# Attention scores with one head per 32-row group of TensorE, instead of one masked head over the whole array

## The edit

Each head of a group gets 32 contraction rows of its own: 24 for the three terms, two for the negated maximum, six for coarse steps of the causal mask. Products `mx` and `sc` contract over 24 to 32 rows and come in pairs of heads, to two PSUM banks. The fine part of the mask is added by products of 32 rows. The DMAs `gh`, `gl`, `qx` are replaced by products with 0/1 matrices (`sq`: a pattern of mask steps and the two parts, added in PSUM), which ScalarE copies to the tiles (`ea`). The query tile per head (`qs[P, GROUPS, HG, TQ]`) becomes one per group. The rotation of the second half of the keys goes from VectorE to GpSimd (`rq`, `ra`, `w1`), but for its swap of rows, a shuffle on VectorE as before. The matrices and patterns are built on GpSimd and ScalarE. Warm-up products go from 14 to 32 in three places, and eight products of zeros (`fl`) are added into the bank of the values. Score blocks are packed so that each exponential has 448 or 512 columns of two banks (40 instructions instead of 48); `pT` has four buffers instead of three. All orders are new.

```diff
-WARM_UP = 14
+WARM_UP = (25, 4, 3)
-NPT = 3
+NPT = 4
+MAX_BANKS = [[(0, 0, 2 * P), (2, CHUNK, 2 * P)], [(1, 0, CHUNK)], [(2, 0, CHUNK)], [(3, 0, CHUNK)], [(3, CHUNK, CHUNK)]]
+SUM_BANKS = [(0,), (1,), (2, 7), (3, 6), (4, 5)]
...
-        qc = sb("qc", [P, GROUPS, TQ], F32R)
-        qs = sb("qs", [P, GROUPS, HG, TQ], F32R)
+        qs = sb("qs", [P, GROUPS, TQ], F32R)
         ks = sb("ks", [P, GROUPS, T], F32R)
...
-                elif kind in ("gh", "gl"):
-                    w.wait_ge(done[made], rank(made, u))
-                    for t, term in enumerate(TERMS):
-                        if term[u > 0] == part:
-                            sp.dma_start(dst, parts_f32[:, u, part, :]).then_inc(rows_loaded[u], 16)
...
+                elif kind == "sq":
+                    t_.matmul(single(task), ident_r[:, :], rows, start=True, stop=False)
+                    w.wait_ge(done["c0"], rank("c0", u))
+                    t_.matmul(single(task), sel[:, 2 * side, gr, :], parts[:, u, 0, :], start=False, stop=False)
+                    w.wait_ge(done[second_part(u)[0]], rank(*second_part(u)))
+                    t_.matmul(single(task), sel[:, 2 * side + 1, gr, :], parts[:, u, 1, :], start=False, stop=True)\
+                        .then_inc(out_sem, 1)
...
+                elif kind == "ea":
+                    a_.activation(dst, single(("sq", u, gr)), ACT.Copy).then_inc(out_sem, 1)
...
                 elif kind == "mx":
-                    for m, a in enumerate(heads):
-                        ins = t_.matmul(bank[:, b, s * wd:(s + 1) * wd], qs[:, h, a, i * P:(i + 1) * P],
-                                        ks[:, h, k0:k0 + wd], start=s == 0, stop=not diag and s == per - 1,
+                        for slot, a in enumerate(unit_heads(half)):
+                            r = slice(ROWS * a, ROWS * a + (ROWS if on_diagonal(block) else TERM_ROWS))
+                            ins = t_.matmul(bank[:, slot, at:at + wd], qs[r, h, i * P:(i + 1) * P],
+                                            ks[r, h, k0:k0 + wd], start=at == 0, stop=False, skip_group_check=True)
...
+                            for q in range(STEPS):
+                                for slot, a in enumerate(unit_heads(half)):
+                                    ins = t_.matmul(cols, steps_ident[r, 96 - ROWS * q:96 + P - ROWS * q],
+                                                    seen[:, :, ROWS * own:ROWS * (own + 1)], start=False, stop=True,
...
                 elif kind == "sc":
-                        t_.matmul(cols[:, m // per, m % per, :], ks[:, gr, kt * P:(kt + 1) * P],
-                                  qs[:, gr, a, OWN * kt:TQ], start=m % per == 0, stop=False, skip_group_check=True)
-                        ins = t_.matmul(cols[:, m // per, m % per, 0:OWN], mask, ident_own[:, 0:OWN],
-                                        start=False, stop=True, skip_group_check=True)
+                        for slot, a in enumerate(unit_heads(half)):
+                            r = slice(ROWS * a, ROWS * a + SUM_ROWS)
+                            ins = t_.matmul(bank[:, slot, at:at + TQ - OWN * kt], ks[r, gr, kt * P:(kt + 1) * P],
+                                            qs[r, gr, OWN * kt:TQ], start=at == 0, stop=False,
+                                            skip_group_check=True)
...
+                        for part in range(OWN // ROWS):
+                            for slot, a in enumerate(unit_heads(half)):
+                                ins = t_.matmul(bank[:, slot, at + ROWS * part:at + ROWS * (part + 1)],
+                                                rows[r, :], ident_own[r, r], start=False, stop=True,
+                                                skip_group_check=True)
...
+                elif kind == "fl":
+                    t_.matmul(ybank[:, :], zero_cols[:, 0:P], zero_cols[:, :], start=first, stop=first,
+                              skip_group_check=True).then_inc(out_sem, 1)
```

More of the change, by code:

```diff
@@ L54 @@
 KN = KQ + NQ
+ROWS = 32
+TERM_ROWS = DH * len(TERMS)
+SUM_ROWS = TERM_ROWS + 2
+STEPS = OWN // 32 * SPLIT
 SWAP = [p ^ GROUPS for p in range(32)]
@@ L66, with unit_heads, on_diagonal, sum_blocks @@
 NSIM = 4
[L69 to L91, removed]
+MAX_BANKS = [[(0, 0, 2 * P), (2, CHUNK, 2 * P)], [(1, 0, CHUNK)], [(2, 0, CHUNK)], [(3, 0, CHUNK)], [(3, CHUNK, CHUNK)]]
+SUM_BANKS = [(0,), (1,), (2, 7), (3, 6), (4, 5)]
+def unit_heads(half):
+    return range(2 * half, 2 * half + 2)
+def on_diagonal(block):
+    i, k0, wd = block
+    return k0 + wd == 2 * P * (i + 1)
+def sum_blocks(m):
+    blocks, at = [], 0
+    for kt in SUM_BANKS[m]:
+        blocks.append((kt, at))
+        at += TQ - OWN * kt
+    return blocks, at
 def parse(text):
@@ L138 @@
[L138 to L141, removed]
+z0 vy st.0 st.1 xv.0 xv.1 rp.1 sw.1 rv.1 rp.0 sw.0 rv.0 v1.1 v1.0 tp.0 sw.2 tp.1 bs.0 mr.0.5 mr.0.3 mr.0.6 mr.0.7
@@ L320, in single, with sum_cols @@
             return banks[:, k, :]
[L322 to L328, removed]
+        def sum_cols(task):
+            gr, m, half = task[1:]
+            return pair(task)[:, :, 0:sum_blocks(m)[1]]
         done = {k: sem(f"{name}_done") for k, name in KINDS.items()}
         LOADS = ("x0", "x1", "wqkv", "rope0", "rope1", "consts", "simw", "ffn_in", "biases", "masks", "ffn_out",
-                 "own", "rows")
+                 "own")
         loaded = {k: sem(f"{k}_loaded") for k in LOADS}
[L334 to L337, removed]
+        mask_moved_loaded = sem("mask_moved_loaded")
         negmax_loaded = [sem(f"negmax_loaded_{h}") for h in range(GROUPS)]
@@ L356, in rank, with wait_rows, load @@
             return RANK[task]
-        def wait_queries(w, group, heads):
-            if group:
-                w.wait_ge(queries_moved, 16 * queries_dmas)
-            else:
-                for a in heads:
-                    w.wait_ge(done[QUERIES[0, a]], rank(QUERIES[0, a], 0, a))
+        def wait_rows(w, group, *chunks):
+            for u in (0, *(1 + c for c in chunks)):
+                w.wait_ge(done["ea"], rank("ea", u, group))
+        def load(engine, k):
+            name = LOADS[k]
+            dst = {"x0": xin[:, 0:TPC, :], "x1": xin[:, TPC:NT, :], "wqkv": wqkv[:, :, :],
+                   "rope0": cs[:, :, 0:CHUNK], "rope1": cs[:, :, CHUNK:T], "consts": consts[:, :],
+                   "simw": simw[:, :], "ffn_in": ffn_in[:, :, :], "biases": biases[:, :],
+                   "masks": masks[:, :], "ffn_out": ffn_out[:, :, :], "own": res[:, :, :]}[name]
+            engine.dma_start(dst, dram[name]).then_inc(loaded[name], 16)
         @block.sync
@@ L413, in _ @@
+                    load(sp, n[0])
+                elif kind == "lm":
+                    for r in range(0, P, ROWS):
+                        sp.dma_start(mask_moved[r:r + ROWS, :], dram["masks"][r ^ ROWS:(r ^ ROWS) + ROWS, 0:P])\
+                            .then_inc(mask_moved_loaded, 16)
                 elif kind == "nr":
@@ L455, in _ @@
                     g.tensor_tensor(rstd[:, s], vareps[:, s], half_neg[:, s], ALU.pow).then_inc(out_sem, 1)
+                elif kind == "rq":
+                    u, = n
+                    w.wait_ge(done["qc"], rank("qc", u))
+                    w.wait_ge(loaded["rope1"], 16)
+                    g.tensor_tensor(tAB[:, u, :, :], qk_row[:, :].unsqueeze(1).to_broadcast([P, 2, CHUNK]),
+                                    cs[:, :, (u - 1) * CHUNK:u * CHUNK], ALU.mult).then_inc(out_sem, 1)
+                elif kind == "ra":
+                    u, = n
+                    w.wait_ge(done["rq"], rank("rq", u))
+                    w.wait_ge(done["sw"], rank("sw", u))
+                    g.tensor_tensor(tAB[:, u, 0, :], tAB[:, u, 0, :], swapped[u], ALU.add).then_inc(out_sem, 1)
+                elif kind == "w1":
+                    u, = n
+                    w.wait_ge(done["c0"], rank("c0", u))
+                    g.tensor_tensor(parts[:, u, 1, :], tAB[:, u, 0, :], parts[:, u, 0, :].bitcast(F32), ALU.subtract)\
+                        .then_inc(out_sem, 1)
                 elif kind == "xo":
@@ L462, in _ @@
                                   [:, :, 0, :]).then_inc(out_sem, 1)
-                elif kind == "qz":
-                    g.memset(qs[:, 1:GROUPS, :, :].bitcast(F32), 0.0).then_inc(out_sem, 1)
+                elif kind == "sz":
+                    g.memset(sel[:, :, :, :].bitcast(F32), 0.0).then_inc(out_sem, 1)
+                elif kind == "iz":
+                    g.memset(steps_ident[:, :], 0.0).then_inc(out_sem, 1)
+                elif kind == "iw":
+                    w.wait_ge(done["iz"], rank("iz"))
+                    w.wait_ge(done["e8"], rank("e8"))
+                    g.tensor_copy(steps_ident[:, 96:96 + ROWS], row_sums[:, 2, :]).then_inc(out_sem, 1)
+                elif kind == "e8":
+                    w.wait_ge(loaded["consts"], 16)
+                    cols = ident.rearrange("p (s a r) -> p s a r", s=2, a=2)
```

(157 more changed lines are left out.)

191 lines of the change are left out of this document (87 added, 104 removed), and 26 rows, old and new, of the table KINDS.

## The program it belongs to

```python
x = L0_attn_x                       # (4, 1024, 128)
xn = _layernorm(x, axis=-1)
x = x + attn(xn, Wqkv, Wproj) + ffn(xn, ...)
# attn
Q, K = _apply_rope(Q, cos, sin), _apply_rope(K, cos, sin)
scores = jnp.einsum('bhqd,bhkd->bhqk', Q, K) / math.sqrt(Dh)
scores = jnp.where(causal, scores, jnp.finfo(scores.dtype).min)
y = jnp.einsum('bhqk,bhkd->bhqd', jax.nn.softmax(scores, axis=-1), V)
# ffn
sc, ix = jax.lax.top_k(sim, KPH)    # 8 of 64, twice, then 8 of the 64 sums
w = jax.nn.silu(w) * jax.nn.softmax(scores, axis=-1)
mlp = (jax.nn.silu(xn @ Wg + bg) * (xn @ Wu + bu)) @ Wd + bd
```

## Where the time went without the edit

| | |
|---|---|
| time, median of 3 runs | 145.78 us (145.23 to 145.93) |
| span of the profiled execution, slowest core | 144.0 us (cores: 140.5 to 144.0) |
| mean granted TensorE clock, die 0 and die 1 | 0.949 and 0.952 |
| busy, TensorE products | 126.5 us (88%), 908 instructions |
| busy, TensorE weight loads | 74.4 us (52%) |
| busy, VectorE | 96.0 us (67%), 190 instructions |
| busy, ScalarE | 72.0 us (50%), 116 instructions |
| busy, GpSimd | 60.8 us (42%), 79 instructions |
| chain that ended last | TensorE 56%, VectorE 25%, DMA 11%, issue 4% |
| DMA | 8.64 MB in 4471 packets, of which 4.33 MB read from HBM |

### One profiled run, no edit

One profiled execution on the slowest core, in us unless ns is written; L12 is line 12 of the kernel. 1 busy time (PEld: TensorE's weight loads), 2 busy tenths in 40 slices (PEclk: granted clock), 3 DMA queues, 4 the chain that ended last, 5 costly groups with the idle time before them and its releaser, 6 DMA issues.

```text
span 144.0 us, 2368 instructions; the slowest of 8 cores (140.5 to 144.0 us)
## 1 busy us (share of the span) xinstructions
PE 126.5 (88%) x908; PEld 74.4 (52%) x908; DVE 96.0 (67%) x190; ACT 72.0 (50%) x116; POOL 60.8 (42%) x79
## 2 busy tenths in 40 slices
PE   6611999990699999999999999999999999999990
PEld 2210656540355567555574554456554485458780
DVE  0589199740869699999958899998999712110021
ACT  3001135850614482096376685764588757755140
POOL 8949200380410457079931399883039740000000
PEclk9965599999569999999999999999999999999999
DMA  4999299999995610000000000000000000000001
GB/s 119 145 314 315 57 201 159 127 126 127 127 226 109 106 17 2 2 5 0 5 0 9 0 0 0 5 0 2 2 5 2 0 5 5 0 0 5 0 0 73
DMA packets 4471, 8.64 MB, mean 60 GB/s; under 512 B 636, under 2 KB 1276, under 8 KB 4460
## 3 DMA queue, kind: packets, MB, share of 16 engines
q1 hardware_dynamic: 4460, 8.50, 30.8%
HBM read 4.33 MB, written 0.26 MB: 32 GB/s over the span
## 4 chain that ended last, share of the span: by engine, by line
PE 56%; DVE 25%; DMA 11%; issue 4%; ACT 1%; POOL 1%; SPq 1%; DVEq 0%; ACTq 0%
PE banks L923 14%; PE banks L894 13%; PE ybank L946 9%; DVE pmax L750 9%; DMA qc<-parts 7%; DVE wsum L786 6%; PE banks L981 6%; DMA pT<-in_x 4%; PE banks L905 4%; PE banks L879 3%; PE banks L927 2%; DVE pT L714 2%; PE banks L962 1%; PE banks L856 1%; PE banks L954 1%
## 5 line engine op out<-in xcount | busy, mean ns | idle before, releaser
L750 DVE TENSOR_REDUCE pmax<-banks 128x2 f32<-128x1024 f32 (+1 forms) x40 | 47.8, 1220 | 6.7 <-PE banks L905 3.4
L601 ACT ACTIVATE pT<-banks 128x1024 f32<-128x1024 f32 (+5 forms) x48 | 37.8, 812 | 24.7 <-PE banks L927 21.9
L894 PE MATMUL banks<-ks,qs 128*128 128x512 f32 (+1 forms) x96 | 30.3, 419 | 5.0 <-DVE qs L742 4.6
L923 PE MATMUL banks<-qs,ks 128*128 128x512 f32 (+7 forms) x128 | 30.8, 345 | 0.5 <-DVE pmax L750 0.4
L923 PEld LDWEIGHTS banks<-qs,ks 128*128 128x128 f32 x128 | 18.1, 189 | 14.3 <-issue 10.4
L512 POOL TENSOR_TENSOR ssum<-sim 128x512 f32<-128x512 f32 x16 | 18.7, 1172 | 16.1 <-ACT sim L625 10.4
L946 PE MATMUL ybank<-pT,vaug 128*32 128x512 f32 (+7 forms) x256 | 21.9, 417 | 0.0
L894 PEld LDWEIGHTS banks<-ks,qs 128*128 128x128 f32 x96 | 15.4, 199 | 11.5 <-issue 9.3
L786 DVE SCALAR_TENSOR_TENSOR wsum<-ssum,best,wsum 128x512 f32<-128x512 f32 x16 | 16.9, 1063 | 0.1
L525 POOL TENSOR_TENSOR coef<-coef,wsum 128x512 f32<-128x512 f32 x8 | 11.7, 1458 | 9.9 <-DVE wsum L786 9.7
L879 PE MATMUL banks<-xnT,ffn_in 128*128 128x512 f32 x24 | 13.3, 651 | 0.0
(11 more groups left out here) (84 smaller groups left out, 147.6 us busy)
## 6 DMA issues: line engine op xcount, KB each, us to landing
ks<-parts SPq DMA_DIRECT2D x6, 256.0 KB, 7.7
pT<-in_rope SPq DMA_DIRECT2D x2, 512.0 KB, 7.6
ffn_in<-in_ffn_in SPq DMA_DIRECT2D x1, 768.0 KB, 10.4
qc<-parts SPq DMA_DIRECT2D x3, 256.0 KB, 9.3
ffn_out<-in_ffn_out SPq DMA_DIRECT2D x1, 640.0 KB, 12.7
qs<-qc SPq DMA_DIRECT2D x12, 48.0 KB
pT<-in_x SPq DMA_DIRECT2D x2, 256.0 KB, 4.5
ks<-gT SPq DMA_DIRECT2D x1, 512.0 KB, 4.5
```

Of the source, the lines that this page charges most:

```text
L601: a_.activation(dst.rearrange("p (b c) t -> p b c t", b=cols.shape[1]), cols, ACT.Exp, scale=SCALE)\
L750: v.tensor_reduce(dst.rearrange("p (b s) -> p b s", b=2), pair(("mx", h, k)).rearrange("p b (s w) -> p b s w", w=wd), axis=AX.X, op=ALU.ma ...
L894: ins = t_.matmul(bank[:, b, s * wd:(s + 1) * wd], qs[:, h, a, i * P:(i + 1) * P], ks[:, h, k0:k0 + wd], start=s == 0, stop=not diag and s ...
L923: t_.matmul(cols[:, m // per, m % per, :], ks[:, gr, kt * P:(kt + 1) * P], qs[:, gr, a, OWN * kt:TQ], start=m % per == 0, stop=False, skip ...
```

## On the chip

Run time went down by 18.1%.

The kernel takes 119.34 us (median of 4 runs, 118.84 to 119.58) against 145.56 us before (median of 4 runs); the ratio is 0.8187, 95% interval 0.815 to 0.8224.

What follows compares the result with a forecast made beforehand. Row transfers bound the kernel until 37 us, then TensorE with VectorE nearly full, TensorE alone in the tail; VectorE becomes the middle's limit. Gains of 8, 4 and 5 sum to 17 us: 145.8 falls to 129, range 120 to 141.

Steps and rivals of the forecast that it cites:

- the middle: First to last maximum: VectorE, its 40 maxima unchanged, becomes the limit; its idle tenth gives 4 us.
- the end: The tail, TensorE-bound for 24 us: cheaper score products give about 5 us.
- row groups overlap: Score products: two heads on separate 32-row groups can overlap, scores at half their cost, about 30 us saved.
- its two prices: Score products before: 350 ns with 512 columns, 150 with 64; about 130 ns of each is unhidden weight load.
- what the overlap costs: On TensorE: 512 small mask products instead of 224, about 10 us more, and 36 moving products, 12.6 us.
- the first piece: Up to the first maximum: products replace transfers, first group's rows cost about 2 us instead of 9.45; net 8 us earlier.
- its idle tenth: VectorE's idle share between first and last maximum, taken as all that could be won there: 4 us.
- The other side: Row groups do not overlap: mask products add 20 us, moving products 12, against 8 gained; near 160 us; slower 0.11.

## Looking back

### Why the prediction was too slow

**Main cause.** The forecast expected 17 us: 8 at the start, 4 in the middle, 5 at the end. The three pieces gave 12.1, 8.5 and 6.0. The gain is TensorE's: pairs of heads that run side by side in separate row groups. With the whole array used by every score and mask product, and orders, zero products and moving products as in the changed kernel, the time was 142.9 us at a granted clock of 0.987 to 1.000; with row groups it is 119.3 us. That is 23.5 of the 26.2 us, and TensorE's busy time differs by nearly the same amount, 23.7 us. It is the running side by side and not the smaller number of rows: with both heads of a pair on the same 32 rows a score product of 512 columns took 350 ns of busy time while the clock still stood at 1.00, as it does over 128 rows, against 233 ns for the same products in the changed kernel. The parts do not add up to the whole: the earlier rows, worth 8.9 us of a first maximum that came 12.1 us earlier, are bought with 16.0 us of extra moving products on TensorE. This would explain why undoing the row groups alone almost gives the old time; it is reckoned from these figures, and no run shows it by itself.

**Right: row groups overlap.** The forecast took it from the value products and halved the scores, 30 us saved; measured 26.2 us (61.1 to 34.9). A score product of 512 columns fell from 350 to 219 ns, not to half. That about 130 ns of a product's price is weight load, as the forecast had it (its two prices, 350 and 150 ns, give 121), no run shows. The Trainium skill, TensorEngine Tiling (Array Packing), Key Properties, says that different tiles can load weights and multiply in parallel; the trace agrees, at a factor of 1.6 for products of 512 columns and 1.75 over all score products.

**About right, in part by luck: what the overlap costs.** Mask products were put at 10 us more; 26.5 us of busy time against 20.3 before is 6.2 us. The moving products were put at 12.6 us and took 16.0. The two misses nearly cancel: 22.6 us forecast, 22.2 measured.

**Mis-sized: the first piece.** The first maximum was to come 8 us earlier and came 12.1 earlier. The replaced transfer gave 8.9 us; another 3.2 us came from rows that were ready earlier (23.4 instead of 26.6 us), for which the sum had no term. The change lists what stands behind most of it: before, VectorE rotated the second half of the keys from 23.25 to 25.96 us, ahead of the last piece of the queries, and this work went to GpSimd. That is read from the trace; no run put it back alone.

**Failed: the middle.** The forecast said that VectorE becomes the limit between the first and the last maximum, and that only its idle tenth could be won, 4 us. The stretch gave 8.5 us, and it is TensorE that limits it: it is recorded as busy for 64.47 of 64.70 us, and the chain of waits runs over it for 57.6 us and over VectorE for 6.4, against 50.4 and 20.7 of 73.2 us before. With the whole array used by every score and mask product the same stretch took 17.6 us more, and VectorE stood idle before its maxima for 21.4 us instead of 4.1. VectorE is nearly full, too, but its work was not fixed, as the forecast took it. Its idle time there fell by only 2.9 us; its work fell by 5.6 us, as the new orders, which the diff lists, put some of it behind the last maximum, where it had been mostly idle. Of the sixteen steps that keep the experts' weights (`kp`) fourteen stood ahead of the last maximum, now eleven do, and they take 9.8 us of the stretch instead of 14.8. No run put the old orders back, so what the orders alone are worth stays open. The 4 us themselves had no working: a tenth of the 72 us is 7.

**Right: the end.** 5 us forecast from cheaper scores, 6.0 measured; with the whole array used by every score and mask product 5.6 of them were gone.

**Missing: the clock.** The forecast had no term for it. The gain depends on the eight products of zeros: without them, and with nothing else changed, the kernel took 140.9 us, because in every execution two to four of the eight cores fell to half clock for a part of the time (mean clock 0.77 to 0.89). The Trainium skill, TensorE: Matmul & The Clock Gate, "What's actually happening", says that the clock gate follows how busy the engine has been recently. Here the record of busy time doesn't tell the cores apart: on a core whose clock fell (at about 53 us) and on one whose clock stayed, TensorE was busy for 15.5 of the 16 us from 40 to 56, and the missing 0.50 us was the same wait for a maximum.

**The other side.** The forecast's strongest way to a loss was that row groups don't overlap, and it put that near 160 us; its own terms (20 and 12 us more, 8 gained) add up to 170. Both are too dark for a full clock: without overlap it is 142.9 us, since score and mask products over the whole array cost TensorE only 23.7 us more than in row groups. With both heads of each pair on the same 32 rows, where the clock falls as well, it is 193.2 us.

### What to carry to other kernels

A product that contracts over few rows belongs in a row group beside another one: here that turned 350 ns into 219, and paid for moving products that took a transfer out of the start. When an engine's idle time seems to bound what can be won in a stretch, ask over which engine the chain of waits runs there, and which of the other engine's work could stand elsewhere. After such a change look at the granted clock of every core, not only at the mean: eight whole-array products of zeros, worth about half a microsecond on a core whose clock stood, decided between 119 and 141 us.

### What the hardware showed that was not expected

The clock falls with TensorE recorded as full. With both heads of each pair on the same 32 rows, so that their score and mask products can't run side by side, it stood at 0.68 to 0.78 on average; on the slowest core TensorE was recorded as busy without a gap from 24 to 52 us, and the clock, 1.00 up to 48 us, was 0.65 in the next 2 us and 0.50 in the 2 us behind them; with the same products over all 128 rows it stood at 0.987 or more. What in the narrow products lets it fall is not shown. It also differs between cores that run the same program in the same execution: without the zero products one core took 114.9 us at 1.000 and another 137.8 us at 0.789.

Moving rows on TensorE is cheap when the products come one behind the other: between 29 and 31 us those with the two parts of the rows appear on the chain with 0.23 to 0.24 us each, for 128 rows and 512 columns, although the records of all 36 add up to 16.0 us of busy time, 0.44 us each.

Part of the earlier start was lost again. The two subtractions that make the second part of the rows took 4.31 us of VectorE (from 19.09 us on), while GpSimd multiplied the last keys from 18.58 to 21.40 us and then ran an addition until 22.85; in the kernel before the same two, with GpSimd idle, took 0.68 us each. The Trainium skill, SBUF — State Buffer, "SBUF: two separate sides", says that VectorE with two SBUF inputs and a GpSimd operation that reads SBUF lock each other out; the trace fits. On core 0 of the same execution GpSimd began that multiplication at 16.34 us, before VectorE's last addition of the rotation (16.91 us), and there it was the addition that took 2.35 us, 0.69 on the profiled core. No run here took the two apart.
